# A one-core transformer block on Trainium2: the weights' maxima transposed after the third projection, and zeroing moved to GpSimd

### What does this kernel compute?

```python
x = x + attention(layernorm(x), ctx, pos)     # cross-attention in each sequence
x = x + ffn(layernorm(x))

# attention
q = rope(x @ Wq, pos); k, v = split(ctx @ Wkv); k = rope(k, pos)
w = softmax(einsum('bqhd,bkhd->bhqk', q, k) / sqrt(8))
attn = einsum('bhqk,bkhd->bqhd', w, v) @ Wout + bout

# ffn: activations and weights rounded to 4 bits and scaled back
sw = max(abs(W)) / 7                          # one scale for each weight matrix
W_q = clip(round(W / sw), -8, 7) * sw
b_q = round(b / (s * sw)) * (s * sw)
h = x_q @ W1_q.T + b1_q                       # x_q: clip(round(x / s1), -8, 7) * s1
y = fake_quant(relu(h), s2, 0, 15) @ W2_q.T + b2_q
```

### Which lines change?

- `weight_max_rows` moves on TensorE from ahead of `project_q(2, 0)` to behind `project_q(2, 1)`; on VectorE `products(2, 0)` stands ahead of `scales()`.
- The bf16 transpositions of the trigonometric parts come ahead of the fp32 ones of block 0 of x, and they swap PSUM banks; `tables(0)` comes ahead of `v_round(0)`. VectorE instead of ScalarE copies block 0 of the transposed x, and its last four row statistics of x move behind `products(0, 1)`.
- The five DMAs that zeroed the second main array are gone. GpSimd clears all of it with memsets in six pieces (two of 128x1024 and four of 128x512, float32), each behind the scaling that reads it. Its memset of the v buffer moves ahead of `rotate(3, 1)`. `load_main_q(1, 1)` moves ahead of the four loads of step 0 of the loop.
- The last low part of k moves ahead of step 2, the three parts of `biases` from steps 1 to 3 to steps 3, 8 and 9.

```diff
# SyncE
-                if it == 0:
-                    sp.wait_ge(ld_zero, ZEROED + 16 * 4)
-                    load_main_q(1, 1)
...
-            for ok in ws_ok:
-                sp.wait_ge(ok, 3)
-            zero_around(1)
             sp.wait_ge(keys_ok[1], KEY_STORES)
             sp.wait_ge(queries_ok[1], QUERY_STORES)
             sp.wait_ge(s_ps, 2 * GROUPS)
             load_max_k(2, 0)
             load_max_q(2, 0)
+            sp.wait_ge(zeros_ok, 8)
+            load_main_q(1, 1)
# GpSimd
+            def clear(i, first, last):
+                pool.wait_ge(ws_ok[i], 1 + max(first - 1, 0))
+                part = raw[:, i, :, :].rearrange("p h n -> p (h n)")[:, first * WIDE:last * WIDE]
+                pool.memset(part, 0.0).then_inc(zeros_ok, 1)
             for n in range(NWIDE):
+                if n == NWIDE - 1:
+                    pool.wait_ge(xT_ps, KD * NWIDE)
+                    pool.memset(xln_or_v[:, 0:WT * DIM], 0.0).then_inc(v_clear, 1)
+                    for i in range(2):
+                        clear(i, 0, 2)
                 rotate(n, 1)
...
                 if n == NWIDE - 1:
-                    pool.wait_ge(xT_ps, KD * NWIDE)
-                    pool.memset(xln_or_v[:, 0:WT * DIM], 0.0).then_inc(v_clear, 1)
+                    for i in range(2):
+                        clear(i, 2, 3)
                 rotate(n, 0)
...
             pool.wait_ge(rot_half, 4 * NWIDE)
+            for i in range(2):
+                clear(i, 3, 4)
# ScalarE
             norm1(0)
-            xT_copy(0)
             act.wait_ge(trigT_ps, 1)
# VectorE
+            for k in range(KD):
+                dve.wait_ge(xT_ps, k + 1)
+                V.tensor_copy(xT[:, 0, k, :], ps[:, KD + k, :]).then_inc(xT_sb, 1)
             mean_over_deviation(1, WT, 2 * WT)
-            for i in range(3 * WT, TILES):
-                row_stats(i)
             products(0, 1)
+            for i in range(3 * WT, TILES):
+                row_stats(i)
...
             weight_row_max()
+            products(2, 0)
             scales()
-            products(2, 0)
             k_low(2)
...
             by_head(0, 1)
+            k_low(NWIDE - 1)
...
                 if step == 2:
-                    k_low(NWIDE - 1)
                     q_low(NWIDE - 1)
-                if 1 <= step < 4:
-                    biases(step - 1)
+                if step in BIAS_STEPS:            # (3, 8, 9)
+                    biases(BIAS_STEPS.index(step))
# TensorE
-            pe.wait_ge(ld_id, 32)
-            x_transposes(0)
             pe.wait_ge(trig_ok, 2)
             pe.wait_ge(consts_ok, 4)
             for i in range(TILES):
-                ins = T.transpose(ps[0:24, 2 + i // 8, :]...
+                ins = T.transpose(ps[0:24, i // 8, :]...
             ins.then_inc(trigT_ps, 1)
+            pe.wait_ge(ld_id, 32)
+            x_transposes(0)                       # now into banks 2 and 3
+            pe.wait_ge(trigT_sb, 1)
+            tables(0)
             pe.wait_ge(ld_wv, 16)
             v_round(0)
-            pe.wait_ge(trigT_sb, 1)
-            pe.wait_ge(xT_sb, KD)
-            tables(0)
...
-                if n == 2:
-                    pe.wait_ge(xT_sb, KD * 3)
-                    weight_max_rows()
                 project_q(n, 0)
                 if last:
                     for g in (2, 3):
                         max_logits(0, 0, g)
                 project_q(n, 1)
+                if n == 2:
+                    pe.wait_ge(xT_sb, KD * 3)
+                    weight_max_rows()
```

More of the change, by code:

```diff
@@ L221, in _build @@
     ZEROED = 16 * 5
+    BIAS_STEPS = (3, 8, 9)
     PARTS2 = ((0, 2 * WT), (2 * WT, 3 * WT), (3 * WT, TILES))
@@ L265, in _, with zero_around @@
                              ).then_inc(ld_misc, 16)
-            def zero_around(array):
+            def zero_around():
                 for j in range(3):
@@ L270, in zero_around @@
                         if heads.stop > heads.start:
-                            sp.dma_start(qk[ROWS * j:ROWS * j + ROWS, array, 0, heads, :].rearrange("r h t -> r (h t)"),
+                            sp.dma_start(qk[ROWS * j:ROWS * j + ROWS, 0, 0, heads, :].rearrange("r h t -> r (h t)"),
                                          qk[ROWS * j:ROWS * j + ROWS, 0, 1, heads, :].rearrange("r h t -> r (h t)")
@@ L275, in _ @@
             sp.wait_ge(zeros_ok, 2)
-            zero_around(0)
+            zero_around()
             sp.dma_start(qk[0:KROWS, 1, 1, :, :].rearrange("r h t -> r (h t)"),
@@ L581, in xT_copy @@
                     act.wait_ge(xT_ps, KD * n + k + 1)
+                    act.wait_ge(xT_sb, KD)
                     nc.scalar.activation(xT[:, n, k, :], ps[:, k, :], ACT.Copy).then_inc(xT_sb, 1)
@@ L618, in _ @@
             norm1(0)
-            xT_copy(0)
             act.wait_ge(trigT_ps, 1)
-            nc.scalar.activation(trigT[:, :], ps[0:24, 2:4, :].bitcast(bf16).rearrange("p b n -> p (b n)"),
+            nc.scalar.activation(trigT[:, :], ps[0:24, 0:2, :].bitcast(bf16).rearrange("p b n -> p (b n)"),
                                  ACT.Copy).then_inc(trigT_sb, 1)
@@ L1085, in constant_row @@
                 V.tensor_scalar(r2c, r2c, C12[:, 1:2], None, ALU.mult).then_inc(r2_ok, 1)
-            weights(1)
             for it in range(TAIL):
@@ L1143, in x_transposes @@
                 pe.wait_ge(xln_ok, n + 1)
-                if n:
+                if n > 1:
                     pe.wait_ge(xT_sb, KD * n)
@@ L1149, in x_transposes @@
                     for i in range(WT):
-                        ins = T.transpose(ps[:, k, i * P:(i + 1) * P], xln[:, i, k * P:(k + 1) * P], ident[:, :])
+                        ins = T.transpose(ps[:, k + (0 if n else KD), i * P:(i + 1) * P], xln[:, i, k * P:(k + 1) * P], ident[:, :])
                     ins.then_inc(xT_ps, 1)
@@ L1206, in _ @@
             for i in range(TILES):
-                ins = T.transpose(ps[0:24, 2 + i // 8, :].bitcast(bf16)[:, (i % 8) * P:(i % 8 + 1) * P],
+                ins = T.transpose(ps[0:24, i // 8, :].bitcast(bf16)[:, (i % 8) * P:(i % 8 + 1) * P],
                                   trig3[:, i, :], ident16[:, :])
             ins.then_inc(trigT_ps, 1)
+            pe.wait_ge(ld_id, 32)
+            x_transposes(0)
+            pe.wait_ge(trigT_sb, 1)
+            tables(0)
             pe.wait_ge(ld_wv, 16)
             v_round(0)
-            pe.wait_ge(trigT_sb, 1)
-            pe.wait_ge(xT_sb, KD)
-            tables(0)
             pe.wait_ge(ld_wq, 16)
```

### Where does the old version spend its time?

One profiled execution on the slowest core, in us unless ns is written; L12 is line 12 of the kernel. 1 busy time (PEld: TensorE's weight loads), 2 busy tenths in 40 slices (PEclk: granted clock), 3 DMA queues, 4 the chain that ended last, 5 costly groups with the idle time before them and its releaser, 6 DMA issues.

```text
span 226.0 us, 5524 instructions
## 1 busy us (share of the span) xinstructions
PE 172.9 (77%) x2077; PEld 116.6 (52%) x2082; DVE 164.1 (73%) x350; ACT 155.4 (69%) x262; POOL 143.8 (64%) x139
## 2 busy tenths in 40 slices
PE   0589898099735571999979769997988859799983
PEld 0264265046315451776657556675766725466663
DVE  2864999847996991578978736888975856859542
ACT  5957887514746832668869846887899986787850
POOL 5280757946193973558887845889988799075100
PEclk9999999669985555569999958999996988999999
DMA  6999996699808988944998997467460000011214
GB/s 145 313 397 335 238 226 200 132 174 321 144 0 232 216 146 178 222 77 100 188 223 203 201 200 162 102 163 130 127 118 7 1 0 3 0 46 49 93 46 139
DMA packets 32221, 33.88 MB, mean 150 GB/s; under 512 B 6348, under 2 KB 29028, under 8 KB 31972
## 3 DMA queue, kind: packets, MB, share of 16 engines
q1 hardware_dynamic: 31872, 33.33, 63.3%
q10 hardware_dynamic: 324, 0.22, 0.3%
HBM read 18.99 MB, written 8.39 MB: 121 GB/s over the span
## 4 chain that ended last, share of the span: by engine, by line
PE 26%; POOL 22%; DVE 19%; issue 16%; ACT 13%; ACTq 1%; DMA 1%; SPq 1%; POOLq 0%; DVEq 0%
POOL prod_or_out L510 9%; POOL proj_or_probs L510 7%; DVE prod_or_out L899 5%; PE ps L1384 5%; PE ps L1372 3%; PE ps L1302 3%; PE ps L1279 2%; ACT ctx_or_p L672 2%; PE ps L1166 2%; DVE nmax L934 2%; POOL x_sb L516 2%; PE ps L1256 2%; DVE v_all L826 2%; PE ps L1138 2%; ACT trig_or_ffn L730 2%
## 5 line engine op out<-in xcount | busy, mean ns | idle before, releaser
L672 ACT ACTIVATE ctx_or_p<-ps 128x512 f32<-128x512 f32 x64 | 37.4, 585 | 25.9 <-PE ps L1256 25.8
L934 DVE TENSOR_REDUCE nmax<-ps 128x8 f32<-128x512 f32 x64 | 42.2, 686 | 17.2 <-PE ps L1195 16.8
L510 POOL TENSOR_TENSOR proj_or_probs<-ctx_or_p,proj_or_probs 128x512 f16<-128x512 f32 x32 | 38.6, 1221 | 21.7 <-ACT proj_or_probs L685 21.7
L510 POOL TENSOR_TENSOR prod_or_out<-ctx_or_p,prod_or_out 128x512 f16<-128x512 f32 x32 | 37.0, 1175 | 5.7 <-ACT prod_or_out L685 5.7
L1256 PE MATMUL ps<-qk,k_st 97*64 97x192 f16 (+2 forms) x416 | 29.8, 264 | 13.2 <-issue 5.1
L1195 PE MATMUL ps<-qk,q_st 96*64 96x192 f16 (+2 forms) x416 | 29.5, 260 | 7.8 <-DVE nmax L934 7.6
L463 POOL TENSOR_TENSOR rot_or_w<-prod_or_out 128x512 f32<-128x512 f32 x16 | 21.0, 1333 | 20.1 <-DVE prod_or_out L899 20.1
L730 ACT ACTIVATE trig_or_ffn<-ps,b1u,sc 128x512 bf16<-128x512 f32 x32 | 23.0, 779 | 7.1 <-PE ps L1372 7.1
L1256 PEld LDWEIGHTS ps<-qk,k_st 97*64 97x64 f16 x416 | 17.2, 123 | 19.2 <-issue 12.0
L1195 PEld LDWEIGHTS ps<-qk,q_st 96*64 96x64 f16 x416 | 18.5, 125 | 16.1 <-issue 8.5
L899 DVE TENSOR_TENSOR prod_or_out<-ps,trig_or_ffn 128x512 f32<-128x512 f32 x32 | 19.8, 682 | 5.7 <-ACT trig_or_ffn L627 2.8
(11 more groups left out here) (128 smaller groups left out, 326.8 us busy)
## 6 DMA issues: line engine op xcount, KB each, us to landing
k_scr<-hl_or_h SPq DMA_DIRECT2D x12, 256.0 KB, 3.9
k_st<-k_scr SPq DMA_DIRECT2D x16, 176.0 KB, 3.9
qk<-q_scr SPq DMA_DIRECT2D x32, 88.0 KB, 4.5
xln_or_v<-v_all SPq DMA_DIRECT2D x16, 144.0 KB, 3.1
qk<-in_w SPq DMA_DIRECT2D x4, 512.0 KB, 10.3
out_y<-prod_or_out SPq DMA_DIRECT2D x8, 256.0 KB, 2.1
x_sb<-in_x SPq DMA_DIRECT2D x1, 1536.0 KB, 9.2
qk<-qk SPq DMA_DIRECT2D x1, 1536.0 KB, 13.8
```

The lines of the kernel that those rows point to most:

```text
L510: nc.gpsimd.tensor_tensor(p_lo[ph % 2][:, cols], p32[:, g, :], p_hi[ph % 2][:, cols], ALU.subtract).then_inc(plo_ok, 1)
L672: nc.scalar.activation(p32[:, g, :], ps[:, 2 + g % 2, :], ACT.Exp, scale=SM_SCALE).then_inc(exp_ok, 1)
L934: V.tensor_reduce(nmax[:, ph % 2, HG * g:HG * g + HG], ps[:, g % 2, :].rearrange("p (h k) -> p h k", k=SEQ), AX.X, ALU.max, negate=True).t ...
```

### What were the times without the change?

| | before |
|---|---|
| median of 3 runs | 226.36 us (224.5 to 227.07) |
| the profiled execution's own time | 227.78 us |
| its span | 226.0 us |
| mean granted TensorE clock | 0.879 |
| busy: PE, DVE, ACT, POOL | 172.9, 164.1, 155.4, 143.8 us |

### Did it help?

Run time went down by 6.8%.

| | before | after |
|---|---|---|
| median of 4 runs | 226.72 us (224.5 to 227.91) | 213.62 us (209.85 to 216.47) |
| ratio | 1 | 0.9319, 95% interval 0.9255 to 0.9383 |
| the profiled execution's own time | 227.78 us | 215.87 us |
| its span | 226.0 us | 212.7 us |
| mean granted TensorE clock | 0.879 | 0.888 |

The kernel is 6.8% faster by the ratio and 5.8% by the medians. The ratio leaves out the two executions of the changed kernel in which TensorE's granted clock was lower (215.87 and 216.47 us, at 0.888 and 0.897) and keeps the other two (211.36 and 209.85 us, at 0.927 and 0.918). The profiled execution is one of the two longer ones, and that of before, too, is at the long end of its kernel's, so places in the two traces are compared with each other.

What follows compares the result with a forecast made beforehand. To about 70 us VectorE and its exchange with GpSimd bound the kernel, then each attention step's slowest engine; 1.5 + 4.5 - 0.5 + 4.5 = 10 us, counted as 9.5, gave 217 us, range 212.5 to 221.5.

Steps and rivals of the forecast that it cites:

- the three places of the gains: Waits at the start, at the weights' maxima and at the main queries' load: 1.5, 4.5 and 4.5 us to be won.
- The zeroing and the load: From 72.45 us, zeroing DMAs hold back the main queries' loads; removing them and loading earlier gives back about 4.5 us.
- The weights' maxima: Block 2's q projection and products no longer wait behind the maxima and scales; products near 46 us, about 4.5 us won.
- GpSimd's clearing: Up to the last rotation, cleared pieces fall mostly into GpSimd's idle time; the last pieces lose 0.5 us.
- The start: Tables earlier and row statistics behind the first products, which begin near 18 us instead of 20.74: about 1.5 us won.
- The discount of 0.5 us for a later limit: Some later loads probably become the next limit, so 9.5 us were counted instead of the sum of 10.
- The strongest case for the other side: GpSimd's memsets wait for late ScalarE scalings, delaying last rotations and next loads: 229 us; slower by over 1% at 0.02.

### Why the time came out below the range

The prediction was 217 us, 9.4 less than before, with 212.5 as the lower bound. Measured were 213.6 us as the median and 0.932 of before, which is 211.0 us. The direction and the three places of the gains were right; in one of them a second wait was missed, and that gain was put too small by 2.7 us. Other terms were off as well and in part made up for each other: the start was put too large, the loss on GpSimd too small and for another reason, and a discount wasn't needed. With every term at its measured size the sum is 11.6 us, which would still have been inside the range; why the ratio lies below it stays open in part, as the last paragraph of this part says.

**The main cause of the result.** ScalarE makes the exponents in groups of four, one group for each attention step of 128 tokens. In the kernel before, the step from the second to the third group of exponents took 14.18 us; it takes 7.00. TensorE's granted clock was 0.50 in it in both. Two waits were taken out of it, one behind the other. The main queries of the second chunk came late, behind four zeroing DMAs and other loads in SyncE's queue: with the zeroing, the late load and the late memset of the v buffer put back and nothing else, the step took 12.63 us. And VectorE made two low parts of 1024 elements a partition and the biases ahead of its row maxima: with the low part of k and the biases put back into it alone it took 9.50 us. With both put back it took 14.09 us, as before. The second cause is the order around the weights' maxima: put back alone, it starts the products of q in block 2 5.0 us later and the third group of exponents 4.6 us later. 1.5 us of the 5.0 are TensorE's clock: behind its wait for the maxima the eight matmuls of that projection took 5.18 us at a granted clock of 0.69, and in the changed kernel 3.70 us at 1.00.

**The zeroing and the load, put at 4.5 us.** This is the step that failed. It took the last wait of the step, 4.99 us of ScalarE at 90.97, for all that the step could lose, and said that the low part which moves out "helps little beyond that". But 8 us earlier in the same step ScalarE had stood 3.02 us, for logits that TensorE made late because VectorE owed it row maxima. Together the step gave back 7.2 us: with the low part and the biases put back alone it was 2.5 us longer. And the part that was counted came out larger than the 4.6 us of TensorE's wait: with the zeroing and the late load put back the step was 5.6 us longer, and with the load alone put back late 1.9 us.

**The weights' maxima, put at 4.5 us.** The size was right: 5.0 us at the products, 4.6 us at the third group. That 1.5 us of it would come from TensorE's clock wasn't foreseen.

**GpSimd's clearing, put at 0.5 us lost.** The lead was 7.1 us at the last products and 6.1 us when ScalarE read the last rotation, so 1.0 us was lost. The memsets aren't the cause: two of them took 0.98 us ahead of that rotation where the v buffer's took 0.96 before. The last rotation itself took 3.47 instead of 2.49 us, because VectorE's low part of k now runs beside it; with that low part put back the rotation took 2.49 us again and the exponents began 1.0 us earlier. The same collision stood in block 2 before, where a rotation took 3.49 us beside a low part of k of 1.39 us; the new order parted those two, and the rotation there took 2.49 us. The Trainium skill ("SBUF — State Buffer", Who interferes with whom) says that a VectorE instruction with two inputs in SBUF and a GpSimd instruction that reads SBUF contend, and that the second waits until the first is done; the lengths agree, 1.89 us for the low part against 1.21 us for the one of block 0, and 0.98 us more for the rotation.

**The start, put at 1.5 us.** Too large. The two traces show 3.05 us, but with the old order put back into the changed kernel the first products began only 0.8 us later, and the first exponents no later at all (64.73 against 64.87). The other 2.2 us come from TensorE, which in the profiled execution of before took 1.94 us for the eight transpositions that took 1.06 us in that run, at the same place. As far as one trace of each shows, the wait of 2.84 us from which the term was worked out was therefore largely one of that execution.

**The discount of 0.5 us for a later limit.** None was needed: the lead was 13.5 us at the third group and 13.2 at the last.

**The strongest case for the other side**, that the memsets hold the rotations up for late scalings, didn't come about: GpSimd waited 0.54 and 0.18 us for ScalarE in front of the first two, in time in which it would have had to wait for VectorE's products anyway.

What stays open is the size of the whole. From the starts in the traces the change is worth 0.8 + 4.6 + 7.2 = 12.6 us, less 1.0 for the slower rotation, so 11.6, or 10.8 without the start's 0.8, of which the first exponents show nothing. With the 2.2 us of TensorE's slow start added, 13.8, the parts cover the lead of 13.5 us at the third group in the traces. Of whole executions the medians say 13.1 us and the ratio 15.4, and 15.4 is more than the parts give. With the zeroing and load and the low part and biases all put back, the kernel was 0.958 of before, 9.5 us less, where the new order of start and maxima gives 5.4 by the traces. In its trace it leads before by 6.5 us at the first exponents, of which 2.2 may be TensorE's slow start, and by 9.3 us at the last; the other 2.8 us came behind the seventh group, where the two kernels don't differ. The granted clock goes the same way: 0.844 to 0.892 in fourteen executions of before that were taken beside the runs, 0.888 to 0.927 in the four of the changed kernel. How much of the whole is owed to it, and how often before has the slow start, wasn't tried.

### What carries over to other kernels?

Add up all the waits of a step, not only the one that ends it: an engine that stands 3 us in the middle and 5 us at the end of the same step loses both, if different things hold it, and a change that takes away one shows little more than its own part. Move a DMA that nobody needs early out of the way of a load that somebody does, or do its work on an engine that is idle there. A wait can cost more than its length: what TensorE does right behind it can run at the lower clock. Before a wait near the start is booked as a gain, compare the lengths of the same instructions in a second trace; there a wait may belong to the execution and not to the program.

### What did the runs show of the hardware?

- TensorE's speed at the start depends on the execution. Eight fp32 transpositions of 128x128 took 1.94 us in one and 1.06 us in another, behind the same instructions, while the granted clock of that stretch read 1.00 for both. It moved the first products of VectorE by 2.2 us.
- Eight float32 matmuls of 128x512 took 5.26 and 5.18 us behind stretches of 6.3 and 5.3 us in which TensorE stood, at mean granted clocks of 0.68 and 0.69, so in part at 1.2 GHz; without such a stretch ahead of them they took 3.70 us at 1.00.
- A GpSimd sum of two 128x512 float32 pairs took 2.49 us alone and 3.47 us beside a VectorE subtraction of 128x1024, which itself took 1.89 instead of 1.21 us.
- A row maximum's DMA of 8 KB issued at 58.86 let the logits that wait for it start at 64.20 in the changed kernel, and one issued at 68.14 let them start at 70.43 before: 5.3 against 2.3 us, among loads of v and stores of k in the same queue.
